# Stores of row tiles between the head weights, and next tokens' normalizations, the first query's and the keys' low parts at other places

**Trace summary.** The page is one execution under the profiler, slowest core; times in us unless marked ns, Lnnn a source line. Parts: engine busy times, 40 slices in busy tenths (PEclk is TensorE's granted clock), DMA queues, the critical chain, the costliest instruction groups (busy, mean ns, idle before and its releaser), DMA issues. The chain is left out here.

```text
span 2028.2 us, 32077 instructions
## 1 busy us (share of the span) xinstructions
PE 1856.0 (92%) x9892; PEld 1605.1 (79%) x9893; DVE 1058.0 (52%) x2524; ACT 632.1 (31%) x1475; POOL 860.6 (42%) x854
## 2 busy tenths in 40 slices
PE   5879999899998999899959999999799999999991
PEld 4368887788787888788847888888699999999980
DVE  2657776677765776667746654444422222222224
ACT  0234443444433444444421111111233332333320
POOL 1313334433344333533321155532546455656755
PEclk8989999899999999999968999999899999999996
DMA  9531121323122230322145033321443444346987
GB/s 288 196 107 32 59 103 43 101 84 115 47 71 76 73 138 16 110 73 85 70 145 214 32 132 142 140 85 19 158 177 125 163 170 163 128 161 191 217 179 179
DMA packets 113435, 243.70 MB, mean 120 GB/s; under 512 B 23081, under 2 KB 41385, under 8 KB 110142
## 3 DMA queue, kind: packets, MB, share of 16 engines
q1 hardware_dynamic: 85768, 158.35, 23.3%
q0 software_dynamic: 18880, 74.72, 12.8%
q10 hardware_dynamic: 8698, 9.51, 1.6%
HBM read 177.24 MB, written 86.93 MB: 130 GB/s over the span
## 5 line engine op out<-in xcount | busy, mean ns | idle before, releaser
L65 PE MATMUL ps_routed<-wt_hi,h_tile_hi 128*128 x632 | 211.5, 335 | 5.1 <-DVE h_tile_lo L2201 5.1
L682 POOL TENSOR_TENSOR qr_lo<-qr_full,qr_hi 128x512 fp32r<-128x512 f32 x64 | 83.0, 1297 | 307.7 <-DVE qr_hi L1207 307.7
L67 PE MATMUL ps_routed<-wt_hi,h_tile_lo 128*128 x632 | 204.8, 324 | 0.0
L66 PE MATMUL ps_routed<-wt_lo,h_tile_hi 128*128 x632 | 204.2, 323 | 0.0
L798 ACT ACTIVATE pt_hi<-ps_attn 128x128 fp32r<-128x128 f32 (+3 forms) x256 | 109.1, 439 | 253.0 <-PE ps_attn L977 251.7
L804 ACT ACTIVATE probs<-ps_attn,nmx 128x128 f32<-128x128 f32 (+3 forms) x256 | 133.9, 527 | 107.7 <-DVE nmx L1223 107.7
L1196 DVE TENSOR_TENSOR pt_lo<-ps_attn,pt_hi 128x128 fp32r<-128x128 f32 (+3 forms) x256 | 123.9, 487 | 78.0 <-ACT pt_hi L798 76.0
L688 POOL TENSOR_TENSOR xt<-xt,gated 128x512 f32<-128x512 f32 x64 | 82.1, 1288 | 193.9 <-DVE gated L1355 193.9
L2208 DVE SCALAR_TENSOR_TENSOR act<-ps_routed,slot_weight,silu 128x352 f32<-128x352 f32 x79 | 46.1, 584 | 216.7 <-PE ps_routed L67 216.7
L2072 POOL TENSOR_TENSOR wt_lo<-raw,wt_hi 128x704 fp32r<-128x704 f32 (+1 forms) x105 | 156.6, 1522 | 0.0
L65 PE MATMUL ps_shared<-h_hi,gu_hi 128*128 128x512 f32 x352 | 137.9, 392 | 13.1 <-POOL gu_lo L1582 13.1
(11 more groups left out here) (302 smaller groups left out, 5097.2 us busy)
## 6 DMA issues: line engine op xcount, KB each, us to landing
raw<-in_w_exp POOLq DMA_DIRECT2D x14, 2176.0 KB, 8.8
head_w_in<-scratch_head_w SPq DMA_DIRECT2D x64, 384.0 KB, 3.1
scratch_xs<-in_blank SPq DMA_DIRECT2D x16, 1320.0 KB, 6.9
rows_in<-scratch_xs SPq DMA_DIRECT2D x80, 256.0 KB, 2.8
scratch_xs<-y SPq DMA_DIRECT2D x79, 256.0 KB, 2.0
wmod<-in_wmod ACTq DMA_DIRECT2D x6, 1024.0 KB, 8.3
scratch_head_w<-head_w SPq DMA_DIRECT2D x16, 384.0 KB, 3.1
raw<-in_w_sgu SPq DMA_DIRECT2D x5, 1024.0 KB, 5.5
```

Source lines behind the costliest of these rows:

```text
L65: nc.tensor.matmul(out, w_hi, x_hi, start=start, stop=False)
L66: nc.tensor.matmul(out, w_hi, x_lo, start=False, stop=False)
L67: return nc.tensor.matmul(out, w_lo, x_hi, start=False, stop=stop)
L682: nc.gpsimd.tensor_tensor(qr_lo[:, par, :], qr_full[:, :], r32(qr_hi[:, par, :]), ALU.subtract).then_inc(qr_lo_ready, 1)
```

**Timings so far.**

- median of three runs: 2028.71 us
- the profiled execution, its own time: 2030.03 us
- its span, first to last instruction: 2028.2 us
- PE busy: 1856.0 us, 92%
- PEld busy: 1605.1 us, 79%
- DVE busy: 1058.0 us, 52%
- POOL busy: 860.6 us, 42%
- ACT busy: 632.1 us, 31%
- mean granted TensorE clock: 0.960 of full

**Computes.**

```
h = layernorm(x) * (1 + ca) + sa
x = x + ga * attention(h)          # latent attention, 16 heads of 128 + 64 rope channels, causal
h = layernorm(x) * (1 + cb) + sb
x = x + gb * moe(h)                # 16 experts, top 4, one shared expert, a router
```

**Modification.** SP stores each row tile before it loads the next head's weights (heads 4 to 7), stores the whole rows behind the fourth tile, and loads head 8 behind them. On GpSimd the keys' low part goes ahead of the first rope query's low part at the end of a batch with one to come. On VectorE the four normalizations of the next batch's tokens leave the middle of step 13: tile 0 goes to the end of step 13, tile 1 into step 14 between the softmax normalizations of tiles 1 and 2, tiles 2 and 3 to the end of step 14. In step 0 of each batch `query_low` for head 1 goes up from behind `invert(2)` to between the third and the fourth `maxima`.

```diff
@@ SP
                     load_x(b)
-                    load_head(b, 4)
+                    for i in range(TT):
+                        store_tile(b - 1, i)
+                        load_head(b, 4 + i)
                     store_rows(b - 1)
-                    for i in range(TT):
-                        load_head(b, 5 + i)
-                        store_tile(b - 1, i)
+                    load_head(b, 8)
                     load_mod2(b)
@@ GpSimd, step 16
                     keys_full(coming)
+                    keys_low(coming)
                     rope_low(coming, 0, 0)
-                    keys_low(coming)
                     modulate(b, 0)
@@ VectorE
-            def normalize_one(b):
+            def normalize_one(b, tiles):
                 dve.wait_ge(rstd_ready, norm_one(b))
-                for i in range(TT):
+                for i in tiles:
@@ VectorE, step 13
                     if coming:
                         inverse(0, slice(0, TT), norm_one(coming))
-                        normalize_one(coming)
                     probs_low(b, k - 1, 0)
...
                     context_low(b, k, j)
                     normalize(b, k, cur, 3)
+                    if coming:
+                        normalize_one(coming, (0,))
                     return
@@ VectorE, every other step but the last
                 maxima(b, k, cur, 2)
+                if first:
+                    query_low(b, k + 1, new)
                 maxima(b, k, cur, 3)
                 invert(b, k, cur, 1)
                 normalize(b, k, cur, 1)
+                if coming and j == 2:
+                    normalize_one(coming, (1,))
                 invert(b, k, cur, 2)
-                if not last:
+                if not last and not first:
                     query_low(b, k + 1, new)
                 elif coming:
                     h_low(coming, 0)
...
                 normalize(b, k, cur, 3)
+                if coming and j == 2:
+                    normalize_one(coming, (2, 3))
```

**Estimate beforehand.** PE, busy 92% of the span, was taken as the bound, losing time in waits and slow clock behind them. Terms -28.1 - 2.7 - 5.2 + 1.6 = -34.4 on 2030.0 give 1995.6, 1994.3 against the median; 8-in-10 range 1982 to 2005.

**After the run.** The kernel now needs 1.5% less time.

The changed kernel takes 1999.07 us (median of four runs, 1993.68 to 1999.83), the kernel before 2028.12 (median of four, 2025.13 to 2032.09): a ratio of 0.985 with a 95% interval of 0.9826 to 0.9874, or 29 us less, 26 to 35 by the interval. The profiled executions differ by 2030.03 - 1999.02 = 31.0 us, their spans by 2028.2 - 1997.2 = 31.0. The mean granted clock went from 0.960 to 0.969.

A forecast was written before the change was run, and what follows sets the result against it.

The forecast's parts named there:

- the slow clock behind the moved normalizations: Step 15: matmuls behind the new PE gap run at a lower clock, 0.7 us, half of the 2.70 us gap's 1.46.
- The stores: Steps 3 and 4: earlier low stores end ScalarE's copy waits, 29.9 us gained, less what is given back; -28.1.
- the 0.6 us given back in each batch: Step 4's first score: the rope query's low part comes late behind GpSimd's weight splits; bounds 0 and 5 us.
- its worst case of 5 us: Upper bound a batch: five VectorE instructions each wait one 1.26 us split, less 1.3 us of idle time.
- The keys' low part: First score of three batches: `kr_lo` made earlier, `qc_lo` late next, 0.9 of the 1.4 us wait goes; -2.7.
- The first query's low part: Steps 0 and 1: made in VectorE's idle time before the fourth maxima, waits of 4.3 and 0.9 us go; -5.2.
- The normalizations: Step 13 back to 20.46 us, -12.5; step 15's transposes late, 3 x 4.7 = +14.1; sum +1.6.
- a wait of 3 to 5 us at the transposes: Sign in step 15: new PE wait at `turn_x` for L1168's tile, with step 14 normalizations of 1 us and more.
- The first, normalizations that cost little: Step 14 normalizations take 0.53 us each, step 15 +2.0, no slow clock; -6.5 instead of +1.6, 1986 us; chance 0.20.
- The second, GpSimd as the bound through `qr_lo`: Steps 3 and 4, batches 1 to 3: PE waits for `qr_lo`, 5 us a batch; 2007 us; chance 0.14.
- The third: Tile i-2's store still lands too late for tile i's copy; only small edits count, -6.3, 2022 us; chance 0.05.
- the fourth: Steps 3 to 5: loads of heads 4 to 6 wait behind GpSimd, PE waits for weights; 2035 us; chance 0.04.

The follow-up runs named there:

- norm_alone: The kernel before with only the four normalizations moved out of step 13 as in the change; 2034.27 us in one execution, beside 2026.89 for the kernel before.
- splits_in_13: The changed kernel with GpSimd's four output weight splits moved from step 14 to the end of step 13 where a batch is to come; 1983.23 us, one execution.
- norm_in_gaps: The changed kernel with the normalizations in step 13 between gated tiles, two behind tile 1, two behind tile 2; 1980.55 us, ratio 0.9762 to the kernel before.

**Why the prediction came out near, and which of its terms were off.**

The forecast of 1994.3 us lies 4.8 below the measured 1999.07; the sum of -34.4 became -31.0 between the two profiled executions. The direction of each part held. Two terms had the wrong size: what the stores give back, which was put down to the wrong engine as well, and the slow clock behind the moved normalizations. That the sum is near owes something to luck, as two errors in step 15 pull against each other: its idle time was taken 2.7 us too long over three batches and its slow clock 4.8 too short.

**The stores: predicted -28.1, measured -26.2.** SP's queue in batch 1 of the changed kernel, to be read against the earlier trace rows:

```profile
370.50 0.36 SPq L602 DMA_DIRECT2D scratch_h_lo<-h_lo_tile  x1
370.99 0.42 SPq L567 DMA_DIRECT2D head_w_in<-scratch_head_w  x1
...
381.00 0.36 SPq L602 DMA_DIRECT2D scratch_h_lo<-h_lo_tile  x1
381.48 0.43 SPq L567 DMA_DIRECT2D head_w_in<-scratch_head_w  x1
```

The low store goes out at 370.50, where it went out at 383.18 (this execution is 1.5 us ahead when step 3 begins), and head 4's load follows 0.5 us behind it, as reckoned; no wait of PE for a head's load is left, and none for the router in steps 1 to 4. ScalarE's copy of tile 2 now waits for PE, not for a DMA (against the earlier trace rows):

```profile
380.67 0.60 ACT L779 ACTIVATE full<-ps_attn 128x512 f32<-128x512 f32 x1 [0.99 <-PE ps_attn L906]
```

and the granted clock behind it is full where it was 0.57 (columns as there):

```profile
386.00:398.00 12.00, 11.42 (x72) 10.05 (x72) 10.28 (x28) 6.61 (x18) 6.55 (x6) 1.00 0.30 78
```

The step that failed is the 0.6 us given back in each batch. Step 3 takes 11.33 us and not step 4's 10.47, so 0.86 comes back, with another 0.2 in step 4 of two batches, and I looked for it at the wrong place. There is no wait of PE for the rope query's low part (L682). PE waits 0.58 in step 3 for a low part of VectorE:

```profile
388.16 0.50 PE L986 MATMUL ps_attn<-pt_hi,v_hi 128*128 128x512 f32 x1 [0.58 <-DVE pt_lo L1196]
```

That wait is 0.58 us from the end of the matmul before, but matmuls of 512 columns start 0.23 us apart in a stream while each row lasts 0.39; by the starts (387.19, 388.16, 388.50) the delay is 0.85, which is the whole 0.86. VectorE is late there, as two of its instructions stretch while GpSimd splits weights, in step 3 of the changed kernel:

```profile
384.24 1.03 DVE L1232 TENSOR_SCALAR probs<-probs,rsum 128x128 f32<-128x128 f32 x1
...
386.26 1.25 DVE L1207 CAST qr_hi<-qr_full 128x512 fp32r<-128x512 f32 x1
```

The same cast takes 0.43 and the same normalization 0.29 in step 0, where GpSimd makes no splits; no run took the splits away here, so this cause is argued from the rows. The prediction had this stretching as its worst case of 5 us, then put the likely value at GpSimd's end of the chain instead of VectorE's. A smaller part of the difference: batch 1's loss of 9.98 was taken for all three, and they were 9.98, 9.38 and 10.14.

**The keys' low part: predicted -2.7, measured -3.2.** The wait left over at the first score of batch 1 is for `qc_lo`, as named:

```profile
352.37 0.36 PE L65 MATMUL ps_attn<-kv_hi,qc_hi 128*128 128x256 f32 x1 [0.32 <-DVE qc_lo L1196]
```

**The first query's low part: predicted -5.2, measured -5.8.** It fits in front of the fourth maxima as reckoned from the earlier trace rows; VectorE in step 0 of batch 1:

```profile
357.55 0.69 DVE L1196 TENSOR_TENSOR qc_lo<-ps_attn,qc_hi 128x512 fp32r<-128x512 f32 x1
358.26 0.70 DVE L1223 CUSTOM_DVE_ANT_0 ps_attn<-ps_attn,mask 128x512 f32<-128x512 f32 x1
```

The maxima start 5.89 us behind the batch's first score (352.37), as they did before (358.15 - 352.26), where 0.1 later was predicted. The waits of 1.42 in three batches and 0.94 in batch 0 went; the steps gained 1.63 each, 0.2 more than the idle time, which counts from the end of the row before and so leaves out what the rows of a stream overlap.

**The normalizations: predicted -12.5 and +14.1, measured -12.7 and +16.2.** This is the term that ate the rest. The rise was forecast at 4.0 us of idle time and 0.7 of slow clock in each batch. PE at the head of step 15 in batch 0 of the changed kernel (against the earlier trace rows):

```profile
306.11 0.39 PE L65 MATMUL ps_attn<-kv_hi,qc_hi 128*128 128x256 f32 x1 [1.58 <-DVE qc_lo L1196]
...
309.29 0.33 PE L900 MATMUL ps_attn<-ident,xn 128*128 128x128 f32 x1 [1.98 <-DVE xn L1168]
310.04 1.33 PE L900 MATMUL ps_attn<-ident,xn 128*128 128x128 f32 x5 [0.42 <-DVE xn L1168]
```

`qc_lo` comes 0.77 us later than before, where the wait was 0.81 (predicted 0.9), and the transposes wait 1.98 + 0.42: new idle time 0.77 + 2.40 = 3.17, and 3.02 and 3.14 in the other two batches. Predicted were 4.0, with a wait of 3 to 5 us at the transposes as its sign, so the idle time was taken too long by some 0.9. The step that failed is the clock: growth of 5.06, 6.14 and 4.99 less the idle time leaves 1.89, 3.12 and 1.85, on average 2.3 where I took 0.7. In batch 0 some 1.6 of the 1.89 is slow clock by the starts of the matmuls: the last five transposes take 1.12 us up to the next row (310.04 to 311.16), at the pace of the earlier trace rows 0.55, and the scores behind them run late by another 1.0. The other 0.3 is idle time that the overlap of the rows hides. The busy time by stretch of the changed kernel, in step 15 of batch 0 and, in two stretches, of batch 1 (columns as in the earlier trace rows):

```profile
308.00:312.00 4.00, 2.29 (x10) 2.10 (x11) 2.06 (x3) 0.28 (x1) 2.97 (x3) 0.74 0.00 0
532.00:536.00 4.00, 3.49 (x16) 3.19 (x16) 1.49 (x5) 0.28 (x1) 1.92 (x2) 0.50 0.00 0
536.00:540.00 4.00, 4.00 (x20) 3.73 (x19) 2.67 (x8) 2.37 (x8) 0.00 (x0) 0.67 0.00 0
```

In batch 1 the clock stands at 0.50, the 1.2 GHz level, in all of 532 to 536, and is back to 2.4 GHz only within the next stretch. Half of what the 2.70 us gap cost was a guess between two rows, and the gap put into it was too short by the prediction's own figures: transposes that start 0.9 after 310.04, do three of the eight by 311.3 and go on at 314.3 stand for 3.0 us and not 2.2, longer than the 2.70. The gaps that came, 1.58 and 1.98 + 0.42 with 0.8 us of work between, cost more than the single one of 2.70. Batch 1 lost 3.1 and the others 1.9 because the low level lasted longer there: in stretches of 2 us the clock is 0.50 and 0.66 in 310 to 314 of batch 0 and full again behind it, and 0.50 in all of 532 to 538 of batch 1. Why it lasts longer behind nearly the same gaps stays open; in norm_alone it is batch 0 that loses most (step 15 at 15.74, 14.64 and 14.99).

The mechanism of the idle time was the one named. VectorE in step 14 of batch 0 of the changed kernel (against the earlier trace rows):

```profile
304.57 0.83 DVE L1168 TENSOR_SCALAR xn<-xn,mv,rstd 128x512 f32<-128x512 f32 x1
...
307.75 2.23 DVE L1168 TENSOR_SCALAR xn<-xn,mv,rstd 128x512 f32<-128x512 f32 x2
```

GpSimd in the same stretch of that kernel:

```profile
307.43 1.52 POOL L698 TENSOR_TENSOR wo_lo<-wo_full,wo_hi 128x512 fp32r<-128x512 f32 x1 [0.18 <-POOL wo_hi L696]
```

Two normalizations take 2.23 us beside a split of 1.52 and the cast that follows it, and 1.00 in splits_in_13, where the splits are moved away. The median of line L1168 went from 535 to 826 ns:

```profile
L1168 DVE TENSOR_SCALAR xn<-xn,mv,rstd x12: 542/826/1480, 297.0 to 756.4; 128x512 f32<-128x512 f32 x12
```

The Trainium skill (SBUF — State Buffer, section Who interferes with whom) says that of a VectorE instruction in a two-port mode and a GpSimd instruction one blocks the other for its whole length. The lengths agree with it (2.23 us for the pair beside GpSimd's instructions, 1.00 without); in which mode the normalizations ran, no row shows.

**The rivals.** The first, normalizations that cost little, would have put step 15 at about 11.9 us; it is 14.9 to 16.0. splits_in_13 shows that it needs GpSimd idle: then step 15 stays below that, at 10.8. The second, GpSimd as the bound through `qr_lo`, has no wait of PE to show; its mechanism, VectorE held up by splits, appears at a sixth of its price (0.86 of 5 us). The third fell with the router's line, the fourth with the absence of any wait for a head's load.

**The balance.** -26.2 - 3.2 - 5.8 - 12.7 + 16.2 = -31.7. What lies ahead of attention took 1.3 us longer in this execution (the first row of L992 comes 0.4 later though batch 0's 0.9 is saved in front of it), attention's other steps give 0.2 and what lies behind attention 0.35 us, which makes the 31.0 between the profiled executions. Against the forecast's -34.4 the stores gave 1.9 us less and step 15 took 2.1 more, while the three small terms gave 0.5, 0.6 and 0.2 more. Between the medians it is 29 us, as the profiled execution of before lay 1.9 us above its median.

**What to carry to other kernels.**

A wait at the head of an engine's DMA list holds up every store behind it: when an engine waits for a buffer whose data were ready long before, look at what stands ahead of the store in its list, and put a transfer that is ready late behind those that are ready earlier. A normalization that is moved off one step is not gone: ask which engine needs it next and what GpSimd does beside its new place; here the same move cost 16.2 us in the one place and nothing in the idle time between gated tiles, which is worth 16.4 us of attention on top of the change. Judge an edit of 3 us by the lengths of its steps in the trace, as the time of one execution scatters more than that.

**What the runs showed of the hardware.**

- Back-to-back normalizations on VectorE and GpSimd instructions beside them stretch each other. Two normalizations took 2.23 us beside a split and a cast, 1.99 beside an addition and 1.00 with GpSimd idle; that split took 1.52 us instead of 1.26 to 1.30, the cast 0.80 instead of 0.60, and an addition in norm_in_gaps 1.53 instead of 1.28. The rows show the pair as one, so in what order the two engines took turns is not shown.
- The granted clock did not fall behind single gaps of PE of 0.6 to 1.4 us: it is 1.00 in every stretch of 2 us from 350 to 364 us of before, around waits of 1.40 and 1.42. It fell to 0.50 behind one gap of 2.70 us (292 to 294 us of before; step 13 lost 4.16 - 2.70 = 1.5 us besides the gap), and behind 1.6 us of idle time, 0.8 of work and 2.0 to 2.4 of idle time (1.9 to 3.1 us besides the gaps). I had weighed a gap by its own length alone.
- What lies ahead of attention, the same code in before and the five kernels made from it, took between 148.65 and 152.52 us (the first row of L992), and what lies behind attention between 1003.2 and 1005.7 us. These differences stand in every single time and cover an edit of 3 us.
